# The sums over columns of a graph layer's tail spread over steps, the last edge item's sums a step sooner, and late stores counted at once

**Trace summary.** How to read it: one execution, slowest core, us unless ns; L and a number is a source line. 1 busy time by engine, 2 the same in 40 slices (tenths; PEclk the granted TensorE clock), 3 DMA queues, 4 the chain that set the end, 5 groups by cost and what they waited for, 6 DMA issues and landing times.

```text
span 559.7 us, 11132 instructions
## 1 busy us (share of the span) xinstructions
PE 516.1 (92%) x2885; PEld 360.8 (64%) x2885; DVE 481.4 (86%) x1396; ACT 436.0 (78%) x1632; POOL 373.4 (67%) x310
## 2 busy tenths in 40 slices
PE   2898999999989999999999999999999999999870
PEld 1455666565656667777777777777777777777550
DVE  5998999899898988888888888989988988988760
ACT  2587877887868898888888888888888888888660
POOL 6877776777850688888888888888677544343315
PEclk9999999999989999999999999999999999999995
DMA  5668888888676787766666665454455433332111
GB/s 144 189 177 251 254 262 255 260 264 254 181 200 240 209 224 208 208 196 188 181 192 190 192 185 160 132 156 146 129 149 152 142 112 115 96 115 79 55 60 36
DMA packets 87767, 97.06 MB, mean 173 GB/s; under 512 B 26404, under 2 KB 56596, under 8 KB 87704
## 3 DMA queue, kind: packets, MB, share of 16 engines
q1 hardware_dynamic: 58807, 71.06, 40.1%
q0 software_dynamic: 28896, 25.29, 19.2%
HBM read 58.10 MB, written 45.04 MB: 184 GB/s over the span
## 4 chain that ended last, share of the span: by engine, by line
PE 67%; DVE 18%; ACT 6%; issue 6%; POOL 1%; DMA 1%; SPq 1%; ACTq 0%; DVEq 0%; POOLq 0%
PE z_ps L578 16%; PE z_ps L579 15%; PE l_ps L566 13%; PE l_ps L533 12%; DVE h L874 4%; DVE e L871 4%; PE side_ps L505 4%; PE l_ps L544 4%; ACT sq L648 3%; DVE net L768 2%; ACT e L639 2%; PE side_ps L559 2%; DVE o_sb L905 2%; DVE net L769 1%; POOL out_dram L422 1%
## 5 line engine op out<-in xcount | busy, mean ns | idle before, releaser
L578 PE MATMUL z_ps<-center,xT 128*128 128x128 f32 (+1 forms) x986 | 192.4, 277 | 4.1 <-DVE h L874 3.9
L578 PEld LDWEIGHTS z_ps<-center,xT 128*128 128x128 f32 (+1 forms) x986 | 155.9, 192 | 55.6 <-issue 35.6
L579 PE MATMUL z_ps<-w3c,h 128*128 128x128 f32 (+1 forms) x986 | 190.9, 276 | 0.0
L648 ACT ACTIVATE sq<-z_ps 128x128 f32<-128x128 f32 (+1 forms) x493 | 129.4, 277 | 77.5 <-PE z_ps L579 77.2
L422 POOL DMA_INDIRECT out_dram<-pair_edge,target_i x100 | 120.7, 1207 | 90.8 <-issue 76.1
L874 DVE SCALAR_TENSOR_TENSOR h<-l_ps,neg_bias,e 128x512 f32<-128x512 f32 (+2 forms) x219 | 163.0, 744 | 7.8
L411 POOL DMA_INDIRECT pair_edge<-pairs_dram,edge_i x100 | 126.7, 1267 | 50.9 <-issue 30.1
L639 ACT ACTIVATE e<-l_ps,bias 128x512 f32<-128x512 f32 (+2 forms) x219 | 147.0, 671 | 14.8 <-PE l_ps L533 6.4
L579 PEld LDWEIGHTS z_ps<-w3c,h 128*128 128x128 f32 (+1 forms) x986 | 149.6, 192 | 0.0
L401 POOL DMA_INDIRECT x_early<-in_x_dram,src_i x100 | 123.1, 1231 | 39.6 <-issue 27.1
L871 DVE TENSOR_SCALAR e<-e,bias 128x512 f32<-128x512 f32 (+2 forms) x219 | 111.8, 510 | 30.7 <-ACT e L639 29.8
(11 more groups left out here) (131 smaller groups left out, 351.4 us busy)
## 6 DMA issues: line engine op xcount, KB each, us to landing
x_sb<-x_items_dram SPq DMA_DIRECT2D x98, 256.0 KB, 4.7
out_dram<-o_sb SPq DMA_DIRECT2D x98, 256.0 KB, 3.9
pairs_dram<-x_early SPq DMA_DIRECT2D x25, 250.0 KB
keyB<-key_rows_dram SPq DMA_DIRECT2D x25, 250.0 KB, 4.4
pairs_dram<-in_edge_attr_dram SPq DMA_DIRECT2D x24, 256.0 KB
x_early<-in_x_dram,src_i POOLq DMA_INDIRECT x100, 5.1
pair_edge<-pairs_dram,edge_i POOLq DMA_INDIRECT x100, 4.6
out_dram<-pair_edge,target_i POOLq DMA_INDIRECT x100
```

The lines of the kernel that those rows point to most:

```text
L578: T.matmul(z, xT[:, c % SLOTS, j * q:(j + 1) * q], center[:], start=True, stop=False)
L579: mm = T.matmul(z, h2[:, c % 2, j * q:(j + 1) * q], w3c[:], start=False, stop=True)
L648: t = A.activation(sq[0:q, j, :], z_ps[c % Z][0:q, j * P:(j + 1) * P], ACT.Square, scale=float(P) ** -0.5, accum_out=ssq[0:q, c % Z, j:j + 1])
```

**Old kernel.**

- time, median of 3 runs (lowest to highest): 560.97 us (558.63 to 561.32)
- the profiled execution's own time, span: 561.5 us, 559.7 us
- TensorE matmuls busy: 516.1 us (92% of the span)
- VectorE, ScalarE, GpSimd busy: 481.4, 436.0, 373.4 us

**Computes.**

```python
def _layernorm(x, axis=-1, eps=1e-05):
    m = jnp.mean(x, axis=axis, keepdims=True)
    v = jnp.var(x, axis=axis, keepdims=True)
    return (x - m) / jnp.sqrt(v + eps)
# x (50000, 128), src (12500,) random rows, edge_attr (12500, 128), W0 (256, 128), W2, W3 (128, 128), all float32
edge_sum = segment_sum(edge_attr, src, num_segments=50000)
inputs = concatenate([x, edge_sum], axis=1)
h = elu(inputs @ W0 + b0)
h = elu(h @ W2 + b2)
x = _layernorm(x + (h @ W3 + b3))
```

**Change tried.** The last edge item's sums are made two steps ahead of its step instead of one. The sums over columns, which were done in one piece at the head of step `END_AT` (turn to a row, copy, product, copy), are cut in four: VectorE's parts and TensorE's turn in step 121, the copy at the end of it, the product at the end of step 122, its copy at the end of that step. From the dense item `PROMPT` (92) on, whose store is issued when all loads are, SyncE waits for each store right behind it and counts it, where it waited for the store before the last. The last edge item's four chunks are scattered each by a count of its own. The sort's compare counts once for its min and max together, and on TensorE, ScalarE and VectorE waits are left out that other waits cover. In the parts cut from the diff below, the calls of ScalarE's and VectorE's functions lose the arguments of such waits, `dense_need` is filled for every chunk, and the waits `at_least(act, z_ready, c - SLOTS + 1)`, `at_least(act, free, c - 1)`, `at_least(act, rstd_ready, c - Z + 1)`, `at_least(act, ssq_ready, c)`, `at_least(pe, h2_ready, c - 1)` and `at_least(dve, o_ready, c - 1)` go.

```diff
--- before.py
+++ after.py
@@ -90,7 +90,7 @@
 
     DONE = [1]
     for group in GROUPS:
-        DONE.append(DONE[-1] + sum(2 if op[0] == "compare" else 1 for op in group))
+        DONE.append(DONE[-1] + len(group))
 
 
     NET_AT = [1]
@@ -103,11 +103,16 @@
     PAIR_X = {2 + 3 * g // 2: g for g in range(NE)}
     PAIR_ATTR = {2 + g: g for g in range(NE)}
     SUM_LEAD = 1
-    SUMS = {EDGE_AT[g] - SUM_LEAD: g for g in range(NE)}
-    END_AT = max(SUMS) + 2
+
+    SUM_AT = [EDGE_AT[g] - SUM_LEAD - (g == NE - 1) for g in range(NE)]
+    SUMS = {SUM_AT[g]: g for g in range(NE)}
+    END_AT = SUM_AT[-1] + 1
     STEPS_END = NI + 5
     FUSED_FROM = 3
-    assert max(PAIR_X) + 4 < min(SUMS) and KEY_AT + 5 < min(SUMS) and END_AT <= LAST
+
+    PROMPT = min(d for d in range(ND) if DENSE_AT[d] + 5 > DENSE_AT[ND - 1 - AHEAD])
+    assert max(PAIR_X) + 4 < min(SUMS) and KEY_AT + 5 < min(SUMS)
+    assert SUM_AT[-1] > EDGE_AT[-2] and END_AT + 1 == EDGE_AT[-1] and EDGE_AT[-1] + 1 == LAST
 
     with ExitStack() as ctx:
         def sb(name, shape, dt=F32):
...
@@ -337,6 +342,9 @@
 
                 sp.wait_ge(stored[d % SLOTS], 16 * (d // SLOTS + 1))
                 sp.sem_inc(dense_out, 1)
+                confirmed[0] = d
+
+            confirmed = [-1]
 
             def pair_x(g):
                 k = g % SLOTS
@@ -368,7 +376,10 @@
                 if item_in(c - 5) and is_dense(c - 5):
                     d = ITEMS[c - 5][1]
                     store(d)
-                    if d >= 2:
+                    if d >= PROMPT:
+                        while confirmed[0] < d:
+                            confirm(confirmed[0] + 1)
+                    elif d >= 2:
                         confirm(d - 2)
                 if c in PAIR_ATTR:
                     pair_attr(PAIR_ATTR[c])
@@ -383,8 +394,6 @@
                         load_keys(g)
                 if c in SUMS and SUMS[c] + SLOTS < NE:
                     load_keys(SUMS[c] + SLOTS)
-            confirm(ND - 2)
-            confirm(ND - 1)
 
         @block.gpsimd
         def _(pool):
@@ -413,12 +422,20 @@
                         in_offset=bass.IndirectOffsetOnAxis(ap=edge_i[0:EP, c:c + 1], axis=0),
                     ).then_inc(pair_got[k], 16)
 
-            def scatter_out(g):
-                need = pool.value_load(dense_need[0:1, g:g + 1], min_val=2, max_val=ND)
-                pool.wait_ge(o_ready, EDGE_AT[g] + 1)
+            def may_scatter(c):
+
+                need = pool.value_load(dense_need[0:1, c:c + 1], min_val=2, max_val=ND)
                 pool.wait_ge(dense_out, need)
                 pool.sem_inc(scatter_on, 1)
+
+            def scatter_out(g):
+                pool.wait_ge(o_ready, EDGE_AT[g] + 1)
                 for c in range(J * g, J * g + J):
+
+                    if g == NE - 1:
+                        may_scatter(c)
+                    elif c == J * g:
+                        may_scatter(J * g + J - 1)
                     nc.gpsimd.indirect_dma_start(
                         out=out[:, :], out_offset=bass.IndirectOffsetOnAxis(ap=target_i[0:EP, c:c + 1], axis=0),
                         in_=pair_edge[0:EP, c, 0:P], in_offset=None, bounds_check=N - 1, oob_is_err=False,
@@ -513,11 +530,14 @@
                     pe.wait_ge(xT_ready, EDGE_AT[g - 1] + 1)
                 return [some(0), some(1)]
 
+            def turn_last():
+
+                pe.wait_ge(last_ready, 1)
+                T.transpose(side_ps[0:EC, 0:P], lastT[:], ident[:]).then_inc(last_turned, 1)
+
             def end_sums():
-                pe.wait_ge(last_ready, 1)
+
                 pe.wait_ge(xT_ready, EDGE_AT[-1] + 1)
-                T.transpose(side_ps[0:EC, 0:P], lastT[:], ident[:]).then_inc(last_turned, 1)
-                pe.wait_ge(last_sum_ready, 1)
                 T.matmul(side_ps[:, P:P + EC], last_sum[0:EC, :], end_mask[0:EC, :], start=True, stop=True)\
                     .then_inc(end_sum_mm, 1)
 
@@ -526,8 +546,8 @@
 
             def layer1(s, c):
                 n = cols(c)
+
                 pe.wait_ge(xT_ready, c + 1)
-                at_least(pe, h1_ready, c - 1)
                 ps = l1_ps[c % 2][:, 0:n]
                 alone = is_dense(c) and not fused(s, 1)
                 mm = T.matmul(ps, w0x[:], xT[:, c % SLOTS, 0:n], start=True, stop=alone)
@@ -552,6 +572,8 @@
 
                 if c == LAST:
                     pe.wait_ge(end_sum_ready, 1)
+                elif c == EDGE_AT[-1]:
+                    pe.wait_ge(last_sum_ready, 1)
                 else:
                     pe.wait_ge(sum_ready, ITEMS[c][1] + 1)
                 for j in range(blocks(c)):
...
@@ -583,8 +605,6 @@
             for c in range(STEPS_END):
                 if c == FUSED_FROM:
                     pe.wait_ge(biases_ready, 3)
-                if c == END_AT:
-                    end_sums()
                 parts = []
                 if item_in(c - 1):
                     parts.append(lambda: layer1(c, c - 1))
@@ -607,6 +627,10 @@
                     beside = [lambda: None, lambda: None, turn_target]
                 elif c in SUMS:
                     beside = sums(SUMS[c])
+                elif c == END_AT:
+                    beside = [lambda: None, turn_last]
+                elif c == EDGE_AT[-1]:
+                    beside = [lambda: None, lambda: None, lambda: None, end_sums]
                 run(parts, beside)
 
         @block.scalar
...
@@ -765,9 +788,9 @@
                     if op == "compare":
                         a, b = (words.rearrange("p (b h d) -> p b h d", h=2, d=d)[:, :, h, :] for h in range(2))
                         low, high = (to.rearrange("p (b h d) -> p b h d", h=2, d=d)[:, :, h, :] for h in range(2))
-                        V.tensor_tensor(low, a, b, ALU.min).then_inc(net_done, 1)
+                        V.tensor_tensor(low, a, b, ALU.min)
                         V.tensor_tensor(high, a, b, ALU.max).then_inc(net_done, 1)
-                        done[0] += 2
+                        done[0] += 1
                     elif op == "flip":
                         mask = flips[:, k if k < LOG else LOG if k == 2 * LOG - 1 else k - LOG, :]
                         V.tensor_tensor(to.bitcast(I32), words.bitcast(I32), mask, ALU.bitwise_xor).then_inc(net_done, 1)
...
@@ -848,29 +871,32 @@
                 spans = sumT[:, g % SUM_SLOTS, :].rearrange("p (j q) -> p j q", q=EP)
                 V.tensor_copy(end_parts[:, J * g:J * g + J, :], spans[:, :, 0:EP:EP - 1]).then_inc(parts_ready, 1)
 
-            def end_sums():
+            def last_parts():
 
                 dve.wait_ge(parts_ready, NE)
                 V.tensor_copy(lastT[:, EC - 1:EC], end_parts[:, EC - 1:EC, 1])
                 link(V.tensor_tensor(tails[:, 1:EC], end_parts[:, 1:EC, 0], goes_on[:, 1:EC], ALU.mult))
                 V.tensor_tensor(lastT[:, 0:EC - 1], end_parts[:, 0:EC - 1, 1], tails[:, 1:EC], ALU.add).then_inc(last_ready, 1)
+
+            def keep_last():
                 dve.wait_ge(last_turned, 1)
                 V.tensor_copy(last_sum[0:EC, :], side_ps[0:EC, 0:P]).then_inc(last_sum_ready, 1)
+
+            def keep_end_sums():
                 dve.wait_ge(end_sum_mm, 1)
                 V.tensor_copy(end_sumT[:], side_ps[:, P:P + EC]).then_inc(end_sum_ready, 1)
 
-            def elu(add_first, c, ps, bias, neg_bias, e, exp_ready, min_ready, h, used, done):
+            def elu(add_first, c, ps, bias, neg_bias, e, exp_ready, min_ready, h, done):
                 n = cols(c)
+
                 dve.wait_ge(exp_ready, c + 1)
                 if add_first:
-                    at_least(dve, used, c - 1)
                     V.scalar_tensor_tensor(out=h[:, c % 2, 0:n], in0=e[:, c % 2, 0:n], scalar=1.0, in1=ps[:, 0:n],
                                            op0=ALU.min, op1=ALU.max).then_inc(done, 1)
                     return
                 mins[min_ready] = mins.get(min_ready, 0) + 1
                 V.tensor_scalar(e[:, c % 2, 0:n], e[:, c % 2, 0:n], 1.0, bias[:, 0:1], ALU.min, ALU.add).then_inc(min_ready, 1)
                 dve.wait_ge(min_ready, mins[min_ready])
-                at_least(dve, used, c - 1)
                 V.scalar_tensor_tensor(out=h[:, c % 2, 0:n], in0=ps[:, 0:n], scalar=neg_bias[:, 0:1],
                                        in1=e[:, c % 2, 0:n], op0=ALU.max, op1=ALU.add).then_inc(done, 1)
 
...
@@ -912,17 +937,14 @@
             split_biases()
             row_constants()
             for c in range(STEPS_END):
-                if c == END_AT:
-                    end_sums()
-
                 def first_layer():
                     if item_in(c - 1):
                         elu(fused(c, 1) and is_dense(c - 1), c - 1, l1_ps[(c - 1) % 2], bias1, neg_bias1, e1, exp1_ready, min1_ready, h1,
-                            l2_ready, h1_ready)
+                            h1_ready)
 
                 def second_layer():
                     if item_in(c - 2):
```

(22 more changed lines are left out.)

**Predicted.** TensorE was taken as the limit for most of the run, the change acting on the tail: outputs 4.3 us ahead, last group 1.0 us behind its output, closing scatter 6.6 us sooner, perhaps 0.2 us cost; 554.6 us, range 551.3 to 557.8.

**Effect.** Run time went down by 0.67%.

| | before | after |
|---|---|---|
| time, median of 6 runs (lowest to highest) | 561.13 us (558.63 to 562.76) | 556.56 us (555.58 to 560.95) |
| span of the profiled execution | 559.7 us | 554.6 us |
| VectorE, ScalarE, GpSimd busy | 481.4, 436.0, 373.4 us | 483.9, 436.5, 373.6 us |
| TensorE matmuls busy | 516.1 us | 513.6 us |

The ratio of the runs is 0.9933, with a 95% interval of 0.9904 to 0.9963: about 3.8 us or 0.67% faster, by the interval 2.1 to 5.4 us (0.37 to 0.96%). The medians are 4.6 us apart and the two profiles 5.1 us.

The account below looks back on a forecast made before the run.

Parts of the forecast that it names:

- a cost of 0.2: Between the last group's scatters: reading four counts instead of one may cost 0.2 us.
- The sums, forecast 4.3 us: Tail, sums over columns between TensorE and VectorE: spread over steps, they move all later items some 4.3 us ahead.
- TensorE's idle time at the sums: TensorE idle 2.09 us before the turn; next first layer starts 3.1 us after its last product (526.61 to 529.70).
- the slow matmuls behind it: After the sums, a pair of 512 column matmuls takes 1.64 us, not 1.02; pairs behind it estimated at another 1.5 us.
- Spreading was not free: Sums over columns spread over steps that are full anyway: claimed to cost about 0.3 us.
- The last group starts behind its own output: Last group's scatters start about 1.0 us behind its output, at 542.3; closing scatter at 548.3 instead of 554.93, 6.6 us.
- the run of eight scatters: Last eight chunks' scatters, back to back from 542.99, 11.94 us; group 23's would start about 6 us earlier, through in time.
- the way to no gain: Last stores land late, last group waits for all, only the backlog's start moves 2 us: 559.0 us; within 0.5%: 0.08.
- The waits left out and the single count of a compare: Covered waits left out of a full engine: 0 to 1 us, from the sort's stretch, none put in the sum.

**Why the prediction was right on the time and missed in three sizes.**

The forecast was 554.6 us in a range of 551.3 to 557.8, faster with a chance of 0.9; the kernel took 556.56 us, against 561.13 us before. The direction and the place, the tail, were right. The gain was forecast at 6.6 us less a cost of 0.2; the profiles show 5.1 us, the timed runs 3.8 us (2.1 to 5.4). That is 0.67% faster with an interval of 0.37 to 0.96%, so that it is over 0.5%, as forecast, is likely and not certain. In the profiles the forecast fell short by 1.4 us: 1.0 in the sums and 0.4 in the gap between the last output and its scatters.

**The main cause.** Nearly all of the gain in the profiles lies in the last 46 us. Measured from the start of the first layer of edge group 23 (the mark) to the closing scatter, the kernel went from 41.08 to 36.08 us, 5.0 us less. Most of it is that TensorE no longer stands idle at the sums over columns, nor runs at the lower clock behind them: with only these sums spread and made sooner the kernel gained 3.14 us of the 5.0 (558.74 us against 561.08, ratio 0.9956, interval 0.9925 to 0.9987). With only late stores counted at once it gained 0.83 us (559.84 us against 561.08, ratio 0.9976, interval 0.9945 to 1.0007, so not clear in the times alone). With both, the covered waits left out, and one count read ahead for each group, it gained 3.93 us, so the two add up. The remaining 1.07 us came with the last group's chunks waiting for a count each and with the read behind the wait for the output. By the rows, an estimate, about 0.2 us of it is the count for each chunk; 0.9 us is that the last store landed sooner in the changed kernel, and why it did stays open.

**The sums, forecast 4.3 us, measured 3.3 us: the term that was mis-sized most.** The step was that TensorE's idle time at the sums and the slow matmuls behind it would go, and all outputs of the tail would come 4.3 us sooner. Both did go, and the last edge output came 3.33 us sooner (545.60 to 542.27 us). Up to the first product of the third layer that follows, the timelines give the split exactly: the last edge item's first layer starts 1.58 us sooner (529.70 to 528.12), and from there to that product it takes 2.67 us instead of 4.37, which is 1.70 us for the clock; together 3.28 us. The forecast had 3.1 us less 0.3 for the idle time and 2.1 for the clock, so the idle time was the part that was off most. The granted clock was 0.58 between 530 and 534 us before and 1.00 after. The pair of matmuls of that first layer, 500 columns each, took 1.64 and 1.92 us in the two profiles with the idle time and 1.03 us in all five without. So half of what the idle time cost came after it. The Trainium skill says in "TensorE: Matmul & The Clock Gate", Part 1, that throttled is the default state and that activity releases it; the trace agrees, with the fall to 0.58 after TensorE had worked 1.03 us of 3.5 us. The listed terms of the forecast were loose too: 3.1, 0.62 and 1.5 us less 0.3 us make 4.9, not 4.3.

**Spreading was not free, as the forecast had it.** It allowed 0.3 us. Three things took more. TensorE reached the last dense item's first layer 0.41 us later than before (522.55 to 522.96), with the turn of the last sums (a transpose), and a wait of 0.18 us for it, now ahead of it. It then stood idle for 0.87 us at the last edge item's transposes, because they write the same PSUM tile and had to wait for VectorE's copy of the turned sums, placed last in VectorE's step. And the product over columns itself takes 0.2 us of TensorE in the full step. Together these are the 1.5 us by which the 1.58 us given back fall short of the idle stretch of 3.1. With that copy moved ahead of the second layer, the 0.87 us were gone, a new wait of 0.3 us came at the next copy, the last edge output came 0.59 us sooner and the closing scatter 0.44 us sooner. The difference is one read of a count, which took 0.455 us instead of 0.29.

**The last group starts behind its own output: right, with a gap that was too small.** The step was that after the change the run of eight scatters would no longer set the end; the last group would start 1.0 us behind its own output, with 0.2 us for reading four counts. One scatter of the group before taken away left the closing scatter where it was (36.07 us behind the mark against 36.08), which shows that the output bounds it, by a margin of some 0.3 us (a ninth scatter in a row could have started at 543.51, and this one started at 543.85). But the gap was 1.58 us, since the read of the count now stands behind the wait for the output; with the read put ahead of the wait, the group before followed its output by 1.02 us instead of 1.55. So the read costs 0.53 us, once. The three later reads of the last group cost nothing, as the pace stayed 1.49 us.

**The last stores: a step that the forecast passed over, and here luck helped.** It took the last group to be free to start when its output is ready, and named a late last store only as the way to no gain. That was close to what happens: in the kernel with only the count changed, GpSimd stood idle for 2.26 us until the last store's count, and in the one with the rest of the change but one count for each group, read ahead, 2.25 us. The last store starts when the one before it has landed, and took 3.04 and 3.02 us there, where it took 2.32 us before the change. In the changed kernel it took only 2.1 us. The last group's first chunk needed a smaller count, which GpSimd passed at 542.90 us, while the last store landed at about 543.1. So the count for each chunk kept the last store off the path, but with this store there were only some 0.2 us to gain from it; with one of 3.0 us it would be about 1 us. Both are estimates. The forecast priced the four counts as a cost of 0.2 us; together with the later read they went with a gain of 1.07 us, and these two were not tried apart.

**The waits left out and the single count of a compare: about nothing, as forecast.** The mark is at 513.85, 514.17 and 514.39 us in the three profiles with the old waits and at 513.74, 513.15, 513.91 and 513.49 us in the four without. The means are 0.56 us apart, and the two sets overlap only just. A gain of half a microsecond is possible and not shown; no kernel was run with this part alone and timed.

**What stays open.** The timed ratio is 3.8 us where the profiles differ by 5.1; the interval holds both, and the runs of one kernel spread over more than 5 us. Why the last store took 3.0 us in two kernels and 2.1 us in the changed one is not shown, and so neither is what the count for each chunk is worth by itself.

**What to carry to other kernels.**

When an engine that bounds the kernel stands idle in a chain of small operations, add to the idle time what the granted clock takes afterwards; here it was as much again. When small work is moved into full steps, look for the buffer that it shares with them, and put the copy that frees it early in the other engine's step. When a count holds back a last group of transfers, see which store each piece really needs, read the count ahead of the wait that comes last, and look up in each kernel's own trace how long the last store took, since it can change by 0.9 us between kernels that issue the same store.

**What the runs showed of the hardware.**

- Reading a count from SBUF into a GpSimd register behind a satisfied wait put 0.53 us in front of the next scatter (1.55 against 1.02 us from output to scatter). Here the sequencer's own rows for it are 0.29 us for the load and 0.15 us for the register operations behind it. In "DMA: Bandwidth & Descriptors", section Latency and other measured facts, the Trainium skill puts the floor of a `tensor_load` at about 600 ns. The trace's row of 0.29 us is below that, and decides for this kernel.

```profile
536.02 0.29 POOLq L427
536.34 0.15 POOLq L427
```

  These are the two pieces in the changed kernel's chain of waits, right behind group 23's output at 535.98 us.
- The same read cost nothing while GpSimd had scatters queued: the last group's scatters stand 1.49 us apart with a read between each two, as they do without.
- The last store of 256 KB took 3.04 and 3.02 us in the two kernels whose counts were one for each group and counted at once, 2.32 and 2.1 us in the two with the old counting, and 2.0 to 2.1 us in the changed kernel and in the two variants of it with these counts. The number of scatters that had started before it does not explain this: it was three in both kernels at 3.0 us and three in the changed kernel as well. The third of them had started 0.9 us before the store in the two slow cases (543.50 and 544.40; 539.73 and 540.64) and 0.43 us before it in the changed kernel (540.52 and 540.95; 0.35 and 0.55 us in the variants). Whether that is the cause was not tried.
